# Graph attention in pairs of edge tiles, with indices loaded by SyncE and the maximum folded into a 33rd column

**Trace summary.** How to read it: one execution, slowest core, us unless ns; L and a number is a source line. 1 busy time by engine, 2 the same in 40 slices (tenths; PEclk the granted TensorE clock), 3 DMA queues, 4 the chain that set the end, 5 groups by cost and what they waited for, 6 DMA issues and landing times. The chain is left out here.

```text
span 3258.2 us, 46798 instructions
## 1 busy us (share of the span) xinstructions
PE 2408.5 (74%) x11119; PEld 1860.2 (57%) x11120; DVE 1607.8 (49%) x3721; ACT 1063.8 (33%) x2410; POOL 773.2 (24%) x890
## 2 busy tenths in 40 slices
PE   2677776888888888699308629995999740999990
PEld 1333343655555555588306528884888630888880
DVE  6888876777777777533622364534110261111113
ACT  0333323666666665222201112223322320222220
POOL 0000003666666664000250141100110005000005
PEclk9999998999999989899559869997999855999995
DMA  6211123666666665000027632220322103455544
GB/s 242 103 60 60 60 76 105 179 174 179 173 179 173 180 174 123 31 0 0 3 97 229 205 110 68 63 78 21 88 68 73 31 2 148 170 189 187 200 174 123
DMA packets 158498, 374.65 MB, mean 115 GB/s; under 512 B 24194, under 2 KB 107575, under 8 KB 153719
## 3 DMA queue, kind: packets, MB, share of 16 engines
q1 hardware_dynamic: 109096, 217.63, 20.2%
q0 software_dynamic: 49360, 156.54, 16.8%
HBM read 297.13 MB, written 76.95 MB: 115 GB/s over the span
## 5 line engine op out<-in xcount | busy, mean ns | idle before, releaser
L1956 PE MATMUL gnn_p<-gnn_y,gnn_counts_wide 128*128 (+1 forms) x2500 | 552.7, 381 | 2.6 <-DVE R_kept L1891 2.4
L792 POOL DMA_INDIRECT kv_pair<-kv,gather_idx x496 | 482.9, 973 | 229.3 <-issue 116.2
L1956 PEld LDWEIGHTS gnn_p<-gnn_y,gnn_counts_wide 128*128 128x128 f32 x2500 | 472.1, 191 | 69.0 <-DVE R_kept L1891 6.9
L930 PE MATMUL p_sums<-weighted_v,onehot 128*128 128x264 f32 x992 | 299.7, 428 | 108.9 <-DVE weighted_v L813 106.2
L921 PE MATMUL p_edge_q<-QX_kept,onehot_turned 128*128 x1000 | 299.6, 426 | 6.6 <-ACT onehot_turned L884 2.0
L1827 ACT CAST gnn_counts_wide<-gnn_counts 128x1664 f32<-128x1664 uint16 x100 | 158.0, 1580 | 420.7 <-PE gnn_p L1956 403.0
L930 PEld LDWEIGHTS p_sums<-weighted_v,onehot 128*128 128x128 f32 x992 | 183.3, 206 | 160.5 <-DVE weighted_v L813 132.2
L836 DVE TENSOR_TENSOR qk_prod<-kv_pair,p_edge_q 128x512 f32<-128x512 f32 x248 | 169.8, 685 | 172.4 <-issue 97.0
L548 PE MATMUL adj_p<-adj_onehot_src,adj_onehot_key 128*128 128x416 f16 x1200 | 234.3, 346 | 13.5 <-DVE adj_onehot_src L524 9.2
L1673 POOL DMA_INDIRECT combine_y<-slots_out,CSLOT x100 | 95.8, 958 | 613.1 <-DVE CSLOT L1705 583.2
L921 PEld LDWEIGHTS p_edge_q<-QX_kept,onehot_turned 128*128 128x128 f32 x1000 | 193.9, 205 | 82.4 <-issue 43.7
(11 more groups left out here) (322 smaller groups left out, 3297.6 us busy)
## 6 DMA issues: line engine op xcount, KB each, us to landing
pack<-experts SPq DMA_DIRECT2D x27, 2052.0 KB, 8.4
gnn_counts<-adj SPq DMA_DIRECT2D x400, 104.0 KB, 2.2
adj<-adj_counts SPq DMA_DIRECT2D x100, 208.0 KB, 1.9
experts_rows<-slots_in SPq DMA_DIRECT2D x60, 256.0 KB, 4.7
slots_out<-experts_y SPq DMA_DIRECT2D x58, 256.0 KB, 5.0
pack<-experts SPq DMA_DIRECT2D x27, 513.0 KB, 4.2
kv_pair<-kv,gather_idx POOLq DMA_INDIRECT x496, 3.6
experts_rest<-experts SPq DMA_DIRECT2D x60, 130.0 KB, 4.8
```

The costliest lines, as they stand in the source:

```text
L792: pool.indirect_dma_start(kv[r][:, j, :], None, a["kv"], bass.IndirectOffsetOnAxis(ap=idx[p][:, 2 * q + j:2 * q + j + 1], axis=0)).then_in ...
L930: mm = pe.matmul(pA[p][:, 0:VW], oh[r][:, j, :], wv[q][:, j, :], start=(q == 0 and j == 0), stop=(q == 1 and j == 1))
L1956: mm = pe.matmul(bank[:, off:off + D], wide[b][:, j * P:(j + 1) * P], y[:, at(n), :].squeeze(1), start=first and off == 0, stop=last and ( ...
```

**Old kernel.**

| | before |
|---|---|
| median of three runs | 3262.21 us |
| profiled execution, its own time | 3260.02 us |
| span of its profile | 3258.2 us |
| TensorE busy (matmul) | 2408.5 us, 74% |
| VectorE busy | 1607.8 us, 49% |
| ScalarE busy | 1063.8 us, 33% |
| GpSimd busy | 773.2 us, 24% |
| mean granted TensorE clock | 0.885 of full |

**Task.**

```python
Q = (h @ Wq).reshape(n, H, HD)          # H = 8 heads, HD = 32
K = (h @ Wk).reshape(n, H, HD)
V = (h @ Wv).reshape(n, H, HD)
score = jnp.einsum('ehd,ehd->eh', K[src], Q[dst]) / np.sqrt(HD) + edge_bias
m = jax.ops.segment_max(score, dst, num_segments=n)
ex = jnp.exp(score - m[dst])
denom = jax.ops.segment_sum(ex, dst, num_segments=n)
attn = ex / denom[dst]
out = jax.ops.segment_sum(attn[:, :, None] * V[src], dst, num_segments=n)
return out.reshape(n, DIM) @ Wp + bp
```

**Change tried.** The groups become two tiles each, a unit of its own, and a turn is eight of them; a table entry is one number, tile plus 512 times window, that `group_of` loads and takes apart. VectorE adds each unit's sums to `ACC` by itself, two units later, ahead of weighing. The indices of a unit come by a small DMA of SyncE and no longer by a copy on GpSimd. Q, K carry a 33rd column in each head (for K a one, for Q the negated maximum times the root of 32, or zero), so that the sum of products holds the maximum; the steps that made offsets, shifted biases and scores on VectorE are gone, and ScalarE takes `DST`, `BIAS` (shifted once, in `qkv`) and a table `WHERE` of destination numbers as operands instead. Long runs of removed lines, which stand in the kernel above, are left out here. A gathered row grows from 512 to 520 floats.

```diff
...
-GT = 4
-GTURN = 4
+GT = 2
+GTURN = 8
+GPACK = 512
...
+QW = HEADS * (HD + 1)
+KVW = QW + D
+TCH = 4
...
-            link(dve.tensor_copy(table[:, :, 0], tv[:]))
-            dve.tensor_copy(table[:, :, 1], wv[:]).then_inc(table_ready, 1)
+            dve.scalar_tensor_tensor(out=table[:], in0=wv[:], scalar=float(GPACK), in1=tv[:], op0=ALU.mult,
+                                     op1=ALU.add).then_inc(table_ready, 1)
...
-                dve.tensor_copy(QX[:, at(n), 0:D], pQ[b][:, 0:D].unsqueeze(1)).then_inc(q_copied, 1)
+                q = heads(QX[:, at(n), :].squeeze(1))[:, :, 0:HD]
+                dve.tensor_copy(q, pQ[b][:, 0:D].rearrange("p (h c) -> p h c", c=HD)).then_inc(q_copied, 1)
...
-            link(dve.tensor_copy(k["SHIFT"][:], bound[:, 3:4]))
+            link(dve.tensor_scalar(k["BIAS"][:], k["BIAS"][:], bound[:, 3:4], None, ALU.add))
...
+            wide = [P, NT + 1, P]
+            pool.tensor_tensor(k["WHERE"][:], C[:, C_IOTA:C_IOTA + P].unsqueeze(1).to_broadcast(wide),
+                               C[:, C_WBASE:C_WBASE + NT + 1].unsqueeze(2).to_broadcast(wide), ALU.add)
...
-                act.copy(kv[b][:], pKV[b][:]).then_inc(kv_ready, 1)
+                act.copy(kv[b][:, QW:KVW], pKV[b][:, D:2 * D])
+                act.copy(heads(kv[b][:, 0:QW])[:, :, 0:HD],
+                         pKV[b][:, 0:D].rearrange("p (h c) -> p h c", c=HD)).then_inc(kv_ready, 1)
...
+def group_of(nc, engine, table, u):
+
+
+    packed, = table_values(nc, engine, table, u, [GPACK * (NT + 1) - 1])
+    why = "the chip computed the table within these bounds"
+    return (nc.s_assert_within(packed & (GPACK - 1), 0, ET, skip_runtime_bounds_check_because=why),
+            nc.s_assert_within(packed >> (GPACK.bit_length() - 1), 0, NT, skip_runtime_bounds_check_because=why))
...
-    RING = 2 * GTURN
+    RING = GTURN
...
-        kv = [sb(f"kv_pair{r}", [P, 2, 2 * D]) for r in range(RING)]
-        idx = [sb(f"gather_idx{b}", [P, GT], I32) for b in range(2)]
-        bias = [sb(f"edge_bias{b}", [P, GT]) for b in range(2)]
...
+        kv = [sb(f"kv_pair{r}", [P, GT, KVW]) for r in range(RING)]
+        idx = [sb(f"gather_idx{r}", [P, GT], I32) for r in range(RING)]
...
+        def over_pairs_of_tiles(eng, step):
             turns = eng.value_load(k["GTURNS"][0:1, 0:1], min_val=2, max_val=NG // GTURN - 1)
-            for s in range(GTURN):
-                step(s, s, 0, True)
+            for r in range(RING):
+                step(r, r, 0, True)
             with eng.Fori(1, turns) as i:
-                for s in range(GTURN):
-                    step(GTURN * i + s, s, i, False)
+                for r in range(RING):
+                    step(RING * i + r, r, i, False)
             return turns
+
+        @block.sync
+        def _(sp):
+            def step(u, r, i, first):
+                t, _ = group_of(nc, ENG.SP, k["GROUPS"], u)
+                if not first:
+                    sp.wait_ge(kv_in[r], 16 * GT * i)
+                    sp.sem_inc(tally, 1)
+                sp.dma_start(idx[r][:], a["src"][:, at(t, GT)]).then_inc(idx_in[r], 16)
+
+            n = over_pairs_of_tiles(sp, step)
         @block.gpsimd
         def _(pool):
...
+            def step(u, r, i, first):
+                wait_if(pool, wv_ready, u + 1 - RING)
+                pool.wait_ge(idx_in[r], 16 * (i + 1))
                 pool.sem_inc(tally, 1)
...
+                for j in range(GT):
+                    pool.indirect_dma_start(kv[r][:, j, :], None, a["kv"], bass.IndirectOffsetOnAxis(
+                        ap=idx[r][:, j:j + 1], axis=0)).then_inc(kv_in[r], 16)
+
+            over_pairs_of_tiles(pool, step)
         @block.vector
         def _(dve):
...
             def weigh(u, r, q):
                 dve.wait_ge(exp_ready, u + 1)
                 dve.tensor_tensor(wv[q][:, :, 0:D].rearrange("p j (h c) -> p j h c", c=HD),
-                                  kv[r][:, :, D:2 * D].rearrange("p j (h c) -> p j h c", c=HD),
-                                  wv[q][:, :, D:VW].unsqueeze(3).to_broadcast([P, 2, HEADS, HD]),
+                                  kv[r][:, :, QW:KVW].rearrange("p j (h c) -> p j h c", c=HD),
+                                  wv[q][:, :, D:VW].unsqueeze(3).to_broadcast([P, GT, HEADS, HD]),
                                   ALU.mult).then_inc(wv_ready, 1)
-            def accumulate(b, p, w, sums):
+            def accumulate(u, q, sums, before):
+                _, w = group_of(nc, ENG.DVE, k["GROUPS"], u)
                 dve.wait_ge(sums_ready, sums)
-                dve.wait_ge(acc_done, b + 2)
-                dve.tensor_tensor(ACC[:, at(w), :], ACC[:, at(w), :], pA[p][:, 0:VW].unsqueeze(1),
+                dve.wait_ge(acc_done, before)
+                dve.tensor_tensor(ACC[:, at(w), :], ACC[:, at(w), :], pA[q][:, 0:VW].unsqueeze(1),
                                   ALU.add).then_inc(acc_done, 1)
...
+            def step(u, r, i, first):
+                q = r % 2
+                dve.wait_ge(kv_in[r], 16 * GT * (i + 1))
+                dve.wait_ge(q_ready, u + 1)
+                wait_if(dve, red_ready, u)
+                dve.tensor_tensor(prod[:], kv[r][:, :, 0:QW], pQ[q][:, :, 0:QW], ALU.mult).then_inc(prod_ready, 1)
+                dve.wait_ge(prod_ready, u + 1)
+                wait_if(dve, exp_ready, u - 1)
+                dve.tensor_reduce(red[q][:].rearrange("p j h -> p (j h)"),
+                                  prod[:].rearrange("p j (h c) -> p (j h) c", c=HD + 1), AX.X,
+                                  ALU.add).then_inc(red_ready, 1)
+                if not (first and r < 2):
+                    accumulate(u - 2, q, u - 1, u)
+                if not (first and r == 0):
+                    weigh(u - 1, (r - 1) % RING, 1 - q)
             dve.sem_inc(acc_done, 2)
...
+            n = over_pairs_of_tiles(dve, step)
             weigh(RING * n - 1, RING - 1, 1)
-            w, _, wlast = table_values(nc, ENG.DVE, k["GROUPS"], RING * n - 3, [NT, ET, NT])
-            accumulate(GTURN * n - 2, 0, w, RING * n)
-            accumulate(GTURN * n - 1, 1, wlast, RING * n)
+            accumulate(RING * n - 2, 0, RING * n, RING * n)
+            accumulate(RING * n - 1, 1, RING * n, RING * n + 1)
         @block.scalar
         def _(act):
             def onehots(u, r, q):
-                act.wait_ge(off_ready, u + 1)
+                t, w = group_of(nc, ENG.Activation, k["GROUPS"], u)
                 wait_if(act, oh_ready, u - 1)
-                for j in range(2):
-                    ins = act.activation(dist[q][:, j, :], iota, ACT.Square, bias=off[q][:, j:j + 1])
+                for j in range(GT):
+                    ins = act.activation(dist[q][:, j, :], where[:, at(w), :].squeeze(1), ACT.Square, scale=-1.0,
+                                         bias=column(k["DST"], t + j))
                 ins.then_inc(dist_ready, 1)
                 act.wait_ge(dist_ready, u + 1)
                 wait_if(act, sums_ready, u - 3)
@@ -881,76 +878,67 @@
             def copy_turned(u, q):
                 act.wait_ge(turned, u + 1)
                 wait_if(act, q_ready, u - 1)
...
+                act.copy(oht[q][:], pT[q][:, 0:GT, :]).then_inc(oht_ready, 1)
+
+            def step(u, r, i, first):
+                q = r % 2
+                t, _ = group_of(nc, ENG.Activation, k["GROUPS"], u)
+                act.wait_ge(red_ready, u + 1)
+                wait_if(act, sums_ready, u - 1)
+                for j in range(GT):
+                    ins = act.activation(wv[q][:, j, D:VW], red[q][:, j, :], ACT.Exp, scale=1.0 / math.sqrt(HD),
+                                         bias=column(k["BIAS"], t + j))
+                ins.then_inc(exp_ready, 1)
+                copy_turned(u + 2, q)
+                onehots(u + 3, (r + 3) % 4, 1 - q)
+
+            act.activation(red[0][:, 0, 0:1], k["EPSC"][:], ACT.Exp)
             onehots(0, 0, 0)
             onehots(1, 1, 1)
             copy_turned(0, 0)
             copy_turned(1, 1)
             onehots(2, 2, 0)
-            over_groups(act, step)
+            over_pairs_of_tiles(act, step)
         @block.tensor
         def _(pe):
             def turn(u, r, q):
                 pe.wait_ge(oh_ready, u + 1)
                 wait_if(pe, oht_ready, u - 1)
-                for j in range(2):
+                for j in range(GT):
                     mm = pe.transpose(pT[q][:, j, :], oh[r][:, j, :], ident)
                 mm.then_inc(turned, 1)
-            def spread_q(u, q, w):
+            def spread_q(u, q):
+                _, w = group_of(nc, ENG.PE, k["GROUPS"], u)
                 pe.wait_ge(oht_ready, u + 1)
-                wait_if(pe, score_ready, u - 1)
-                for j in range(2):
-                    mm = pe.matmul(pQ[q][:, j, 0:VW], oht[q][:, j, :], QX[:, at(w), :].squeeze(1), start=True,
+                wait_if(pe, prod_ready, u - 1)
+                for j in range(GT):
```

(175 more changed lines are left out.)

29 lines of the change are left out of this document (12 added, 17 removed).

**Forecast.** GpSimd and VectorE were taken to bind the edge stage together. 228 units at 2.7 us are 616 us for 737, 121 less, with some 5 us given back elsewhere: 3145 us, range 3095 to 3210.

**After the run.** Run time went up by 4.0%.

The changed kernel takes 3394.14 us (median of eight runs, 3389.66 to 3397.74) where the kernel before takes 3262.2 us (median of eight): a ratio of 1.0403, 95% interval 1.0392 to 1.0415. It is 132 us slower.

What follows compares the result with a forecast made beforehand.

Steps and rivals of the forecast that it cites:

- 224 or 232 units in place of 248: Edge stage: a window spans about 18 tiles, five groups of four or nine pairs, so 224 or 232 units for 248.
- GpSimd's copy and its wait fall away: GpSimd in the edge stage: without index copy and wait, two 0.974 us calls with some 0.33 us issue each, about 2.6 us.
- VectorE's operations add up to 2.5 us a unit: VectorE keeps product, sum and weighing, gets the 422 ns accumulation every unit: 2.47 us, 2.5 with rows of 33 columns.
- its 3.4 us stall in each turn: VectorE loses 80.5 us in 24 waits, ascribed to registers loaded at the turn's start; claimed to fall away.
- Register loads in each unit: TensorE, ScalarE and VectorE load registers each unit; TensorE was taken to show 0.43 us for one.
- Some 5 us lost outside of the stage: Wider table operations and ScalarE's second copy per node tile were estimated to give back some 5 us.
- Engines this close disturb each other, so 2.7 us a unit: Edge stage unit: 2.7 us taken, above GpSimd's about 2.6 and VectorE's 2.5; 228 units are 616 us for 737.
- Slower if the accumulation waits out weighing and the sums: VectorE's accumulation, only two units behind, adds some 0.8 us: 228 units at 3.3 us, 3280 us; slower had chance 0.07.

**Why the prediction was wrong.**

The prediction was 3145 us, range 3095 to 3210, and faster with a chance of 0.90; the kernel takes 3394.14 us. The cause of the measured outcome is the order of two of TensorE's steps, a swap that the description of the change does not mention. The changed kernel lets TensorE spread Q for the unit after next before it sums up the unit before, and with four one-hot buffers that puts sums, clipping of the one-hots, their turn, their copy and the spread in one ring, a chain of waits that comes back to its start one unit later, every 3.72 us. Put back alone, the old order took the changed kernel from 3394.14 to 3098.18 us; swapped alone, the kernel before went from 3261.39 (median of thirteen) to 3449.64 us. So the order costs 296 us in the changed kernel and 188 us in the kernel before. All else in the change gains 163 us with the old order, and 55 us with the new one, where the ring sets the pace. The time with the old order, 3098.18 us, lies in the predicted range, near its lower end: what the prediction counted was about right apart from its margin of 2.7 for 2.54 us a unit, and it left out the ring.

Point by point:

- *224 or 232 units in place of 248.* Right: 224.
- *GpSimd's copy and its wait fall away, two calls of 0.974 us with 0.33 us of issue remain, 2.6 us a unit.* Right as a bound: with TensorE's old order a unit took 2.54 us, GpSimd's calls (963 ns) and their issue (0.30 us each) filling all of it. The wider row of 520 floats did not slow a call: 974 ns before.
- *VectorE's operations add up to 2.5 us a unit, and its 3.4 us stall in each turn goes.* Right: 697, 703, 684 and 429 ns, which is 2.51 us, and no such stall in the list of waits. That register loads had caused the stall was not tested alone. With the old order VectorE was busy for 379 of 400 us and still did not bind.
- *Register loads in each unit.* They cost no time that can be seen: with all of them in place, and TensorE's old order, GpSimd's calls alone set the pace. The 0.43 us that the prediction took for one load was TensorE's wait ahead of the spread, which no row ties to a load.
- *Some 5 us lost outside of the stage.* The start of the stage came 5.1 us later. The 8.2 us behind it I had not counted; with TensorE's old order they were 2.0.
- *Engines this close disturb each other, so 2.7 us a unit.* This is the step that failed: a unit took 3.83 us. The step took the slowest engine's busy time with a margin, as if the engines overlapped freely, and never followed a unit from engine to engine. In the new `step` of TensorE `spread_q` stands ahead of `sum_up`; in the kernel before they stand the other way round, in lines that the diff leaves out. ScalarE's wait in `onehots` for the sums of four units ago gives the rest. The durations stand in the timeline of the kernel before:

```profile
912.14 0.43 PE L914 MATMUL p_turned<-C_kept,onehot 128*128 128x128 f32 x2
...
912.41 1.06 PE L930 MATMUL p_sums<-weighted_v,onehot 128*128 128x264 f32 x4
912.64 0.35 ACT L884 COPY onehot_turned<-p_turned 128x256 f32<-128x256 f32 x1
...
913.30 1.05 PE L921 MATMUL p_edge_q<-QX_kept,onehot_turned 128*128 x4
913.61 0.51 ACT L878 ACTIVATE onehot<-dst_distance,C_kept 128x256 f32<-128x256 f32 x1
```

  With these (sums 1.06, clipping 0.51, turn 0.43, copy 0.35, spread 1.05 us) the ring adds up to 3.4 us before any hand-over, more than the 2.98 us that a unit then took.
- *Slower if the accumulation waits out weighing and the sums, 0.8 us a unit, 3280 us.* Slower came, and this wait with it, 1.45 us a unit on average, but the wait is not the cause: with weighing put ahead of the accumulation the time was 3390.8 us, and with TensorE's old order the accumulation, left where it was, waited 2.8 us in 400.

The Trainium skill says in "PSUM — Partial Sum Buffer", section "Engine vs sequencer instructions", that a weight load may overlap matmuls in flight but that matmuls start and complete in program order, while the queues of ScalarE and VectorE are strictly first in, first out. The trace agrees: the sums stood 1.45 us behind the spread with all that they read ready.

In "Perfetto Trace Analysis", section "DMA Optimizations", the Trainium skill names generating descriptors as a bottleneck of its own, told by an engine busy with slices. With TensorE's old order the trace looks like that: GpSimd's gather calls and their issue filled all of 400 us, and the product of K and Q waited only 6.2 us for their data. No run gave GpSimd fewer calls, so that they set the pace there is read from the trace alone.

**What to carry to other kernels.**

When an engine's steps are put in another order, follow one unit through all engines and write down for each wait which earlier unit frees what it needs; if the chain comes back to the same step of the next unit, the sum of its durations is a floor for the unit, however idle every engine looks. An engine's queue is part of that chain: an instruction that is ready stands behind one that is not, and the profile books the wait to the one in front. Where two engines wait for each other in every unit by the same count, look for such a ring before looking at any operation's cost, and test it by the order alone, in both kernels.

**What the runs showed of the hardware.**

VectorE's stall at the loop's turn in the kernel before cost TensorE more than the stall itself. In the windows view of the kernel before (TensorE, weight load, VectorE, ScalarE, GpSimd busy; granted clock of TensorE as a share of full; DMA share; GB/s):

```profile
902.00:904.00 2.00, 0.01 (x1) 0.01 (x1) 2.00 (x6) 0.00 (x0) 1.58 (x2) 1.00 0.71 176
904.00:906.00 2.00, 2.00 (x5) 1.52 (x6) 2.00 (x7) 1.45 (x6) 1.14 (x2) 0.59 0.65 209
906.00:908.00 2.00, 2.00 (x7) 1.52 (x6) 0.69 (x4) 0.88 (x4) 1.47 (x2) 0.56 0.56 156
908.00:910.00 2.00, 1.98 (x10) 1.34 (x8) 2.00 (x7) 1.45 (x4) 1.39 (x3) 1.00 0.70 172
```

and TensorE's two lines behind the stall in its timeline:

```profile
903.99 1.80 PE L930 MATMUL p_sums<-weighted_v,onehot 128*128 128x264 f32 x4 [3.17 <-DVE weighted_v L813]
...
905.58 1.97 PE L921 MATMUL p_edge_q<-QX_kept,onehot_turned 128*128 x4
```

TensorE stood still for 3.17 us, up to 903.99, and when work came the granted clock was near the lower of its two levels (1.2 of 2.4 GHz) for most of the next 4 us. Four matmuls of the sums took 1.80 us there and four of the spread 1.97, where the same took 1.06 and 1.05 us later: 1.66 us more busy time for that turn, none of which stands in a list of waits. With the stall gone and TensorE's old order the granted clock over the whole stage was 0.99, against 0.93 before. The Trainium skill's "TensorE: Matmul & The Clock Gate", section "What's actually happening", says that the throttled clock is the default and that activity releases it. The rows above agree: the clock was at 0.59 and 0.56 behind the idle stretch and, with TensorE at work, back at 1.00 in the last row.
